# The first twelve tiles of a graph convolution take their source rows from raw x instead of from the source table

### What does this kernel compute?

```python
h = relu(layernorm(x))
for layer in (1, 2):
    z   = concat(h[dst], h[src], edge_attr)
    msg = sigmoid(z @ Wf + bf) * softplus(z @ Ws + bs)
    out = segment_sum(msg, dst) / max(count(dst), 1)
    h   = (out - rmean) * rsqrt(rvar + 1e-5) * gamma + beta + h
return x + h
```

### Which lines change?

Group 0 no longer takes its rows from the source table. Its indices are loaded first, by ACT's queue; POOL gathers the 12 x 128 raw rows of x into the message buffer while the tables are made; DVE forms their LayerNorm, in part ahead of the flag that says that the edges are sorted and in part between the target units; PE transposes them between the target units; ACT takes the relu into the first columns of the xT buffer; and PE adds their product with the source weights to the products of group 0 in PSUM. DVE then copies these products where it added gathered rows before. POOL's stream from the source table begins with group 1. xT is loaded after the products of group 0, since its buffer holds their operands until then. The sync queue's first step waits for the early rows and not for table rows.

```diff
         @block.sync
...
-                for g in range(2):
-                    load_sources(layer, g, g, 0)
+                load_sources(layer, 1, 1, 0)
...
                     if more:
                         for h in range(QUADS):
+                            if layer == 0 and known and g == 0:
+                                sp.wait_ge(early_landed[h], 16 * QUAD)
+                                continue
                             sp.wait_ge(rows_landed[3 * q + h], rows_value(layer, q, h, i))
...
-                sp.dma_start(xT[:, :], x_cols).then_inc(xT_landed, 16)
                 sp.wait_ge(spread_ready, 1)
                 load_targets(2, 0)
+                sp.wait_ge(z_ready, RING)
+                sp.dma_start(xT[:, :], x_cols).then_inc(xT_landed, 16)
                 for layer in range(LAYERS):
...
         @block.gpsimd
...
+            pool.wait_ge(src_landed[0], 16)
+            for h in range(QUADS):
+                for j in range(QUAD):
+                    pool.indirect_dma_start(
+                        out=message[:, h, j * F:(j + 1) * F], out_offset=None, in_=x_rows[0:nodes, :],
+                        in_offset=bass.IndirectOffsetOnAxis(ap=src_i[:, 0, h * QUAD + j:h * QUAD + j + 1], axis=0))\
+                        .then_inc(early_landed[h], 16)
             nc.gpsimd.memset(sums[:, :], 0.0).then_inc(g_added, 1)
...
                 def step(g, q, i):
+                    if layer == 0 and isinstance(g, int) and g == 0:
+                        return
                     pool.wait_ge(src_landed[q], 16 * landings(layer, i))
...
-                        if not (isinstance(g, int) and g < 2):
+                        if not (isinstance(g, int) and g < (2 if layer else 3)):
                             pool.wait_ge(z_added, n - 5)
...
-                    run_groups(pool, gathers(layer), 2)
+                    run_groups(pool, gathers(layer), 4)
...
         @block.scalar
+            act.dma_start(src_i[:, 0, :], src_cols[:, 0:GROUP]).then_inc(src_landed[0], 16)
...
+            act.wait_ge(early_step, 2 * GROUP)
+            nc.scalar.activation(early_deviation[:, :], early_moments[:, :, 1], ACT.Sqrt, bias=eps[:, 0:1])\
+                .then_inc(early_sqrt, 1)
             nc.scalar.preload_act_table_set("natural_log_exp_and_others")
+            for h in range(QUADS):
+                act.wait_ge(early_made, h + 1)
+                nc.scalar.activation(early_hT(h), ps[:, EARLY_AT:EARLY_AT + QUAD * P], ACT.Relu)\
+                    .then_inc(early_taken, 1)
             flag = is_sorted(act)
...
         @block.vector
...
+            for t in range(GROUP):
+                if t % QUAD == 0:
+                    dve.wait_ge(early_landed[t // QUAD], 16 * QUAD)
+                nc.vector.bn_stats(early_stats[:, t, :], message[:, t // QUAD, (t % QUAD) * F:(t % QUAD + 1) * F])\
+                    .then_inc(early_step, 1)
+            for t in range(GROUP):
+                dve.wait_ge(early_step, t + 1)
+                nc.vector.bn_aggr(early_moments[:, t, :], early_stats[:, t, :]).then_inc(early_step, 1)
             dve.wait_ge(in_window_summed, 1)
             nc.vector.tensor_scalar(sorted_flag[0:1, 0:1], ...
...
             def place_nodes():
+                dve.wait_ge(early_taken, QUADS)
                 for at in NODE_AT:
...
                     dve.wait_ge(z_ready, n + 1)
+                    at, width = Z_AT[r], tiles * C
+                    if layer == 0 and isinstance(n, int) and n < RING:
+                        nc.vector.tensor_copy(z[:, r, 0:width], ps[:, at:at + width]).then_inc(z_added, 1)
+                        return
                     dve.wait_ge(rows_landed[s], k)
...
+            def early_norms(h):
+                for t in range(h * QUAD, (h + 1) * QUAD):
+                    rows_t = message[:, t // QUAD, (t % QUAD) * F:(t % QUAD + 1) * F]
+                    nc.vector.tensor_scalar(rows_t, rows_t, early_moments[:, t, 0:1], early_rstd[:, t:t + 1],
+                                            ALU.subtract, ALU.mult).then_inc(early_normed, 1)
             batch_norms()
-            take_target(0)
+            dve.wait_ge(early_sqrt, 1)
+            nc.vector.reciprocal(early_rstd[:, :], early_deviation[:, :]).then_inc(early_step, 1)
+            for u in range(UNITS):
+                take_target(0, u)
+                if u == 0:
+                    dve.wait_ge(early_step, 2 * GROUP + 1)
+                if u < QUADS:
+                    early_norms(u)
...
         @block.tensor
...
+                    early = layer == 0 and isinstance(n, int) and n < RING
+                    if early:
+                        pe.wait_ge(early_taken, h + 1)
                     for k in range(tiles_of(g, h)):
                         e = (h * QUAD + k) * P
                         last = nc.tensor.matmul(ps[:, Z_AT[h] + k * C:Z_AT[h] + (k + 1) * C],
                                                 left[:, q, e:e + P], right[:, layer, q, :],
-                                                start=True, stop=True)
+                                                start=True, stop=not early)
+                        if early:
+                            last = nc.tensor.matmul(ps[:, Z_AT[h] + k * C:Z_AT[h] + (k + 1) * C],
+                                                    early_hT(h)[:, k * P:(k + 1) * P], wsrc[:, 0, :],
+                                                    start=False, stop=True)
...
                         make(i)
+                        if layer == 0 and kind == "d" and 2 <= u + 1 <= UNITS - 1 and u <= QUADS:
+                            early_transposes(u - 1)
+            def early_transposes(h):
+                pe.wait_ge(early_normed, (h + 1) * QUAD)
+                if h:
+                    pe.wait_ge(early_taken, h)
+                for j in range(QUAD):
+                    at = EARLY_AT + j * P
+                    last = nc.tensor.transpose(ps[:, at:at + P], message[:, h, j * F:(j + 1) * F], ident[:, :])
+                last.then_inc(early_made, 1)
```

More of the change, by code:

```diff
@@ L149, in cgconv_kernel @@
         message = sb("message", [P, RING, QUAD * F])
+        early_stats = sb("early_stats", [P, GROUP, 6])
+        early_moments = sb("early_moments", [P, GROUP, 2])
+        early_deviation = sb("early_deviation", [P, GROUP])
+        early_rstd = sb("early_rstd", [P, GROUP])
         onehot = sb("onehot", [P, 2, GROUP * WINDOW])
@@ L164, in cgconv_kernel @@
         LATE_COUNT_AT = PART_AT[0]
+        EARLY_AT = 6 * BANK
         G_SUM_AT = 4 * BANK
@@ L210, in cgconv_kernel @@
         gather_open = sem("gather_open")
+        early_landed = [sem(f"early_landed{h}") for h in range(QUADS)]
+        early_step = sem("early_step")
+        early_sqrt = sem("early_sqrt")
+        early_normed = sem("early_normed")
+        early_made = sem("early_made")
+        early_taken = sem("early_taken")
         loads_open = sem("loads_open")
@@ L292, in landings, with early_hT @@
             return i + (layer * USES + 1)
+        def early_hT(h):
+            return xT[:, h * QUAD * P:(h + 1) * QUAD * P]
         def quads_of(g):
@@ L306, in rows_value @@
         def rows_value(layer, q, h, i):
+            if q == 0:
+                return i * 16 * QUAD + layer * 16 * QUAD * USES
             before = 16 * QUAD * slot_uses(q, h)
@@ L561, in _ @@
             with sp.Else():
+                sp.wait_ge(early_taken, QUADS)
                 sp.dma_start(xT[:, :], x_cols).then_inc(xT_landed, 16)
@@ L863, in batch_norms, with take_target @@
                 dve.wait_ge(affine_step, 4)
-            def take_target(layer):
-                for u in range(UNITS):
+            def take_target(layer, only=None):
+                for u in range(UNITS) if only is None else [only]:
                     i = PLAN.index(("d", layer, u))
@@ L908, in add_rows @@
                     dve.wait_ge(z_ready, n + 1)
+                    at, width = Z_AT[r], tiles * C
+                    if layer == 0 and isinstance(n, int) and n < RING:
+                        nc.vector.tensor_copy(z[:, r, 0:width], ps[:, at:at + width]).then_inc(z_added, 1)
+                        return
                     dve.wait_ge(rows_landed[s], k)
-                    at, width = Z_AT[r], tiles * C
                     nc.vector.tensor_tensor(z[:, r, 0:width], ps[:, at:at + width], gathered[:, s, 0:width], ALU.add)\
```

### What did one profiled run look like?

One profiled execution on the slowest core, in us unless ns is written; L12 is line 12 of the kernel. 1 busy time (PEld: TensorE's weight loads), 2 busy tenths in 40 slices (PEclk: granted clock), 3 DMA queues, 4 the chain that ended last, 5 costly groups with the idle time before them and its releaser, 6 DMA issues.

```text
span 2085.6 us, 31747 instructions
## 1 busy us (share of the span) xinstructions
PE 1538.8 (74%) x7604; PEld 1298.6 (62%) x7604; DVE 1683.4 (81%) x2038; ACT 1469.7 (70%) x1702; POOL 1533.4 (74%) x1627
## 2 busy tenths in 40 slices
PE   7777877777877778777866776767666776776676
PEld 6566666666666666665755665656555665665565
DVE  6888888878888878888867787777878787877777
ACT  3767677767777767777756776777767677776766
POOL 3777777777777777777747777777777777777775
PEclk9888788879888878888887888897888788888887
DMA  8767666666767676767656676666666666767674
GB/s 280 180 168 178 167 168 172 173 171 164 176 167 177 163 173 169 174 167 176 169 132 163 161 170 159 166 164 165 163 163 168 160 168 156 173 157 172 157 174 108
DMA packets 165437, 350.96 MB, mean 168 GB/s; under 512 B 54177, under 2 KB 76706, under 8 KB 165282
## 3 DMA queue, kind: packets, MB, share of 16 engines
q0 software_dynamic: 77376, 211.39, 39.3%
q1 hardware_dynamic: 87618, 138.99, 28.2%
q10 hardware_dynamic: 416, 0.27, 0.0%
HBM read 332.81 MB, written 17.69 MB: 168 GB/s over the span
## 4 chain that ended last, share of the span: by engine, by line
POOL 30%; issue 23%; PE 18%; DMA 13%; DVE 11%; DVEq 2%; SPq 2%; POOLq 1%; ACT 0%
POOL gathered L609 30%; PE ps L1254 11%; DMA gathered<-source_table,src_i 9%; PE ps L1275 4%; DMA src_i<-src_cols 3%; DVE message L931 3%; DVE work L920 3%; DVE onehot L946 2%; DVE work L911 2%; PE ps L1303 1%; DVEq L1036 1%; PE ps L1306 1%; DVE left L900 1%; PE ps L1223 1%; SPq L403 0%
## 5 line engine op out<-in xcount | busy, mean ns | idle before, releaser
L609 POOL DMA_INDIRECT gathered<-source_table,src_i x1612 | 1526.6, 947 | 537.0 <-issue 498.8
L1254 PE MATMUL ps<-right,left 128*128 128x256 f32 x3224 | 1019.6, 472 | 438.9 <-DVE message L931 428.2
L1254 PEld LDWEIGHTS ps<-right,left 128*128 128x128 f32 x3224 | 719.1, 233 | 606.3 <-DVE message L931 294.9
L697 ACT ACTIVATE ps<-work 128x1024 f32<-128x1024 f32 x404 | 414.7, 1026 | 496.4 <-DVE work L911 492.2
L911 DVE TENSOR_TENSOR work<-ps,gathered 128x1024 f32<-128x1024 f32 x404 | 489.8, 1212 | 140.0 <-DMA gathered<-source_table,src_i 106.6
L920 DVE SCALAR_TENSOR_TENSOR work<-work,ps 128x1024 f32<-128x1024 f32 x404 | 488.8, 1210 | 29.0 <-issue 25.4
L1275 PEld LDWEIGHTS ps<-onehot,message 128*128 128x128 f32 x3224 | 483.2, 217 | 32.8 <-DVE message L931 4.4
L1275 PE MATMUL ps<-onehot,message 128*128 128x64 f32 x3224 | 462.6, 293 | 3.3 <-DVE message L931 3.3
L703 ACT ACTIVATE ps<-ps 128x1024 f32<-128x1024 f32 x404 | 406.8, 1007 | 12.8
L701 ACT ACTIVATE ps<-ps 128x1024 f32<-128x1024 f32 x404 | 395.5, 979 | 0.1
L686 ACT ACTIVATE ps<-work 128x512 f32<-128x512 f32 x404 | 242.6, 601 | 79.7 <-DVE work L920 52.7
(11 more groups left out here) (83 smaller groups left out, 276.5 us busy)
## 6 DMA issues: line engine op xcount, KB each, us to landing
dst_b<-dst_row SPq DMA_DIRECT2D x136, 384.0 KB
left<-edge_feats SPq DMA_DIRECT2D x136, 384.0 KB
gathered<-source_table,src_i POOLq DMA_INDIRECT x1612
right<-target_table SPq DMA_DIRECT2D x136, 64.0 KB
source_table<-pair_tables SPq DMA_DIRECT2D x33, 128.0 KB
target_table<-pair_tables SPq DMA_DIRECT2D x33, 128.0 KB
source_table<-gathered SPq DMA_DIRECT2D x5, 640.0 KB, 4.0
target_table<-work SPq DMA_DIRECT2D x4, 640.0 KB, 3.3
```

The source lines that it names most:

```text
L609: pool.indirect_dma_start(out=gathered[:, slot, k * C:(k + 1) * C], out_offset=None, in_=source_table[layer][0:nodes, :], in_offset=bass.I ...
L697: nc.scalar.activation(half, z[:, h, 0:width], ACT.Abs).then_inc(act_step, 1)
L1254: last = nc.tensor.matmul(ps[:, Z_AT[h] + k * C:Z_AT[h] + (k + 1) * C], left[:, q, e:e + P], right[:, layer, q, :], start=True, stop=True)
```

### How fast was the old version?

| | before |
|---|---|
| median of 3 runs (lowest, highest) | 2087.59 us (2087.45, 2088.7) |
| profiled execution, its own time | 2087.78 us |
| its span in the trace | 2085.6 us |
| POOL busy | 1533.4 us (74%) |
| DVE busy | 1683.4 us (81%) |
| PE busy, granted clock | 1538.8 us (74%), 0.841 |
| ACT busy | 1469.7 us (70%) |

### What happened to the run time?

Run time stayed within half a per cent, up by 0.26%.

The changed kernel takes 2094.08 us (median of 20 runs, 2090.54 to 2096.56) against 2087.97 us for the kernel before (20 runs, 2086.91 to 2090.76): a ratio of 1.0026, 95% interval 1.002 to 1.0032 (the two medians alone give 1.0029). It is slower by about 6 us. The profiled execution took 2096.37 us, with a span of 2094.4 us; it lies at the upper end of these runs.

The account below looks back on a forecast made before the run. GpSimd's 1612 gathers, 1.24 us each, were taken to bound the kernel. Twelve fewer could save up to 15 us, but late indices would start group 2 at 67.5 us against 65, losing 2.5 us: 2090 us, range 2083.5 to 2095.5.

Parts of the forecast that it names:

- the direction and the mechanism of the forecast: Whole kernel: slower, at 2090 us, as GpSimd's gather stream breaks ahead of group 2; slower by over 0.2% had chance 0.34.
- the loss of 2.5 us: Start of group 2's gathers on GpSimd: about 67.5 us against 65 before, 2.5 us lost and kept from there.
- the twelve gathers that left GpSimd's stream: Head of GpSimd's gather stream: up to 15 us could go, but only if the stream stays unbroken.
- That GpSimd bounds the kernel and a shift of its stream stays to the end: GpSimd's 1612 gathers, 1.24 us each with issue, bound the kernel; after group 2 starts the shift stays.
- That the stream would break ahead of group 2, on the indices: GpSimd after group 1: group 2's indices are needed at 50 us, not 65, but are issued only near 62 us.
- That the target units, the five steps that make the target table, would take 2.5 us longer: Before the spreading at 40.72 us: early norms and transposes cost VectorE and TensorE about 2.5 us.
- That the twelve more products, 24 passes of TensorE, cost 5.6 us: Group 0's matmuls double: 24 more passes at 0.23 cost 5.6 us, so the products end at 58 us.
- That the indices would be issued near 62 us: Sync queue's first step: group 2's indices issued near 62 us, behind xT, after group 0's products end at 58 us.
- That the five loads of that step, xT first, would take 6 to 9 us: Sync queue after group 0's products: xT, features, window, targets and indices take 6 to 9 us with the gathers idle.
- That a faster end, with group 2 at 60 us: Group 2's start: 60 us and kernel 2082.5 us if indices avoid queueing behind xT and target units absorb the early work.

### Why was the prediction right or wrong?

The forecast was 2090 us, a range of 2083.5 to 2095.5 and, as the likeliest outcome (0.49), a time within 0.2% of before. Measured were 2094.08 us, in the range but 0.26% slower than before (interval 0.2% to 0.32%). So the direction and the mechanism of the forecast came, but its likeliest outcome did not: the loss of 2.5 us that it was added up from was 6.1 us.

The main cause: the twelve gathers that left GpSimd's stream were worth 15 us, but the stream then stood still for 23.6 us, from group 1 to group 2, because the indices of group 2 are loaded only after the products of group 0, and those now end later, and xT's 1632 KB are queued ahead of the indices. Group 2 starts at 71.96 us instead of 65.02. Three runs, each with one part of this undone, took the loss back: with group 2's indices loaded at the start 2086.66 us, with xT issued behind the indices 2088.39 us, with the second product of the first twelve tiles left out 2088.76 us, against 2087.85 us for the kernel before, measured beside them.

Step by step:

- That GpSimd bounds the kernel and a shift of its stream stays to the end: held for the loss. After the restart the gathers follow each other at 1.25 us as before; the shift is 6.9 us at group 2 and 6.6 us at the end of the first layer. A gain did not stay in the same way: with the indices of groups 2 and 3 loaded at the start, group 4 began 3.9 us ahead of the kernel before and group 5 only 0.9.
- That the stream would break ahead of group 2, on the indices: held; the view of GpSimd's waits names them, 23.6 us.
- That the target units, the five steps that make the target table, would take 2.5 us longer with the early work in between: 3.1 us (the spreading of targets, which follows them, starts at 43.83 us against 40.72).
- That the twelve more products, 24 passes of TensorE, cost 5.6 us at 0.23 us for a pass (24 at 0.23 are 5.5): with them left out group 0's products ended 5.3 us earlier, and the kernel took 5.3 us less. In the profiled execution group 0's products took 6.5 us longer (13.5 us, 45.83 to 59.29, against 7.0), as the first passes took 0.43 us each and the later ones 0.22: the granted clock was 0.50 of full speed (1.2 GHz) until about 51.6 us and 1.00 behind that, in the kernel before 1.00 from 46 us on. TensorE had been idle for 4.31 us ahead of these products, 3.99 before. In the run with xT behind the indices, where the clock was back at full from about 49.9 us on, the same products took 12.3 us.
- That the indices would be issued near 62 us: 62.42. This came out so well by luck: the products ended 1.3 us later than forecast (59.3 against 58), and the indices were issued 3.1 us behind them and not 4.
- That the five loads of that step, xT first, would take 6 to 9 us with the gathers idle, so that group 2 starts at 67.5 us: this is the term that was mis-sized. From the issue of xT at 59.33 the indices needed until 71.2, 11.9 us. From their own issue to the first gather the forecast left 5.5 us (62 to 67.5), and 9.5 us were needed: 4.0 of the 4.5 us by which the restart was missed. With xT moved behind the indices the same way took 5.5 us. What should have set the size is the time of xT itself: 11.1 us to landing before, 8.7 us in the changed kernel with GpSimd idle, so xT by itself took as long as was allowed for all five.
- That a faster end, with group 2 at 60 us, hangs on the indices not queueing behind xT and on the target units absorbing the early work: the indices do queue, as that run showed, and the target units took 3.1 us longer. With xT out of the way alone the kernel was not faster than before, since group 2 then started at 66.05 us against 65.02.

The Trainium skill, "DMA: Bandwidth & Descriptors", section "Queues, rings and completion order", says that the loads a sequencer issues share one ring on each DMA engine and that an engine consumes its descriptors in ring order. The runs agree: 9.5 us from the indices' issue to the gather behind xT, 5.5 us ahead of it.

What the forecast did not see is that curing the wait for group 2 does not bring the gain. With group 2's indices at hand the wait moved to group 3 (13.87 us), with group 3's too it moved to group 4 (8.72 us) and group 5 (3.28 us), and the kernel took 2088.13 us. The engines that consume the rows set when the later indices are loaded, and in that last run they were 2 us later than in the kernel before (the ninth quad's addition at 87.26 us against 85.12). That the early work and its products make them later is argued from these times and not shown. What remains open is whether an earlier end of group 0's products together with all indices loaded ahead would keep any of the 15 us; that was not tried.

### What carries over to other kernels?

Taking work off the head of a stream that bounds the kernel gains only as long as the stream can run on: look for what the next item waits for (here an index load two groups ahead, tied to another engine's progress), and compute when that arrives with the work gone. Work that is moved onto other engines to open a stream earlier also delays what those engines release; the delay of a release can come back as a wait of the stream. A large load that loses its early place should be issued behind small loads that somebody waits for, not ahead of them: here the kernel took 5.7 us less with that, which undid the loss and brought no gain.

### What did the runs show of the hardware that was not expected?

A fill by GpSimd went with a standstill of VectorE. In the changed kernel the clearing of sums moved from 4.57 us to 20.00 us, beside two small VectorE instructions; the timeline of that stretch:

```profile
19.66 3.23 DVE L852 TENSOR_SCALAR window_ids<-base,part_id 128x68 f32<-128x68 f32 x1
19.83 3.06 DVE L854 TENSOR_TENSOR dst_rel<-dst_f,base 128x816 f32<-128x816 f32 x1
20.00 2.84 POOL L622 MEMSET sums<- 128x3264 f32 x1
```

The same two instructions took 0.26 and 1.00 us before; here both end at 22.9 us, with the fill (22.84), and the count of edges within their windows, which follows them, ends 1.8 us later (26.41 against 24.65 us). In the run with group 2's indices loaded at the start the fill met other work:

```profile
17.95 4.60 DVE L835 TENSOR_SCALAR rows<-rows,moments,rstd 128x128 f32<-128x128 f32 x5
19.63 2.84 POOL L626 MEMSET sums<- 128x3264 f32 x1
24.07 0.26 DVE L863 TENSOR_SCALAR window_ids<-base,part_id 128x68 f32<-128x68 f32 x1
24.24 1.00 DVE L865 TENSOR_TENSOR dst_rel<-dst_f,base 128x816 f32<-128x816 f32 x1
```

The five merged in the first row normalise rows of x; one of them took 3.57 us, where the median is 0.34 us, and ended at 22.55 us, the fill at 22.47. The two small instructions, now behind the fill, took 0.26 and 1.00 us again. So the delay goes with the fill and not with the instructions; in both runs the held instruction had begun beside the last early gather, just ahead of the fill (at 19.66 and about 19.0 us), so that the gather may have a part in it. The Trainium skill, "SBUF — State Buffer", section "Who interferes with whom", says that VectorE and GpSimd share a pair of ports, held for a whole instruction, and that a tensor_scalar can need it. Both traces agree with that for the tensor_scalar; the tensor_tensor behind it may merely have waited its turn. That the ports are what held it is argued and not shown.
